# Deformable-convolution network: GpSimd's gathers without TensorE's gate, and h's bias moved to the head of VectorE's slot

**Trace summary.** The page is one execution under the profiler, slowest core; times in us unless marked ns, Lnnn a source line. Parts: engine busy times, 40 slices in busy tenths (PEclk is TensorE's granted clock), DMA queues, the critical chain, the costliest instruction groups (busy, mean ns, idle before and its releaser), DMA issues.

```text
span 1799.0 us, 32197 instructions
## 1 busy us (share of the span) xinstructions
PE 1638.3 (91%) x10144; PEld 924.8 (51%) x10144; DVE 1405.4 (78%) x3450; ACT 963.1 (54%) x1475; POOL 1238.6 (69%) x1159
## 2 busy tenths in 40 slices
PE   2899999999999999999999999999989999997655
PEld 0555564555556465555646555554645555553221
DVE  4347788788878888787888978888887888786664
ACT  4674656566565555555565656646565565533212
POOL 0007777777777777777777777777767777777773
PEclk9999999999999999999999999999999999998666
DMA  7017677878787787778778787777778777777774
GB/s 225 1 55 230 190 246 246 274 244 263 210 278 234 238 269 258 242 221 273 223 257 255 250 268 240 253 210 259 239 230 276 247 254 214 233 232 228 249 217 151
DMA packets 142455, 412.96 MB, mean 230 GB/s; under 512 B 24518, under 2 KB 25030, under 8 KB 142150
## 3 DMA queue, kind: packets, MB, share of 16 engines
q0 software_dynamic: 92160, 302.06, 56.1%
q1 hardware_dynamic: 49814, 106.27, 15.7%
q10 hardware_dynamic: 304, 2.44, 0.6%
HBM read 339.37 MB, written 71.30 MB: 228 GB/s over the span
## 4 chain that ended last, share of the span: by engine, by line
PE 51%; DVE 15%; issue 12%; POOL 8%; ACT 7%; DMA 6%; ACTq 0%; DVEq 0%; POOLq 0%
PE bank L738 19%; POOL sb_rows L319 8%; PE bank L720 8%; PE bank L752 7%; DMA sb_rows<-table,sb_ridx 5%; DVE sb_rows L536 4%; PE bank L711 4%; PE bank L827 4%; DVE sb_val L544 4%; PE bank L727 3%; PE bank L770 3%; ACT sb_split L395 3%; DVE sb_split L577 3%; PE bank L805 3%; DMA sb_diff<-w_off 1%
## 5 line engine op out<-in xcount | busy, mean ns | idle before, releaser
L319 POOL DMA_INDIRECT sb_rows<-table,sb_ridx x1152 | 1236.5, 1073 | 516.2 <-issue 444.8
L536 DVE SCALAR_TENSOR_TENSOR sb_rows<-sb_rows,sb_frac 128x256 f32<-128x256 f32 x1152 | 497.8, 478 | 158.7 <-DMA sb_rows<-table,sb_ridx 153.7
L738 PE MATMUL bank<-sb_split,sb_wg 128*128 128x512 f16 x2304 | 562.5, 391 | 41.7 <-ACT sb_h_sb L421 23.3
L738 PEld LDWEIGHTS bank<-sb_split,sb_wg 128*128 128x128 f16 x2304 | 221.6, 99 | 332.6 <-issue 108.0
L544 DVE SCALAR_TENSOR_TENSOR sb_val<-sb_rows,sb_frac 128x128 f32<-128x128 f32 x1152 | 328.8, 347 | 15.3
L720 PE MATMUL bank<-sb_valT,sb_wd 128*128 128x512 f32 x576 | 322.7, 644 | 0.0
L349 ACT ACTIVATE sb_valT<-bank 128x512 f32<-128x512 f32 x288 | 170.6, 592 | 253.2 <-PE bank L711 252.9
L367 ACT ACTIVATE sb_conv_sb<-bank,sb_bias 128x512 f32<-128x512 f32 x256 | 173.5, 684 | 217.2 <-PE bank L738 178.5
L752 PE MATMUL bank<-sb_fold_sb,sb_conv_sb 128*64 128x64 f32 x4096 | 261.1, 280 | 1.7 <-ACT sb_conv_sb L367 1.6
L752 PEld LDWEIGHTS bank<-sb_fold_sb,sb_conv_sb 128*64 128x64 f32 x4096 | 243.8, 207 | 31.1 <-issue 27.9
L711 PE MATMUL bank<-sb_eye_sb,sb_val 128*128 128x128 f32 x1152 | 182.9, 283 | 69.8 <-DVE sb_val L544 51.1
(11 more groups left out here) (76 smaller groups left out, 1011.6 us busy)
## 6 DMA issues: line engine op xcount, KB each, us to landing
table<-sb_table_sb SPq DMA_DIRECT2D x144, 256.0 KB, 4.3
sb_xs<-x SPq DMA_DIRECT2D x64, 512.0 KB, 8.1
out<-sb_res SPq DMA_DIRECT2D x128, 256.0 KB, 3.9
sb_rows<-table,sb_ridx POOLq DMA_INDIRECT x1152, 4.4
sb_rows<-w_group ACTq DMA_DIRECT2D x2, 1152.0 KB, 14.1
sb_wd<-w_def SPq DMA_DIRECT2D x1, 576.0 KB
sb_w<-w_in SPq DMA_DIRECT2D x1, 256.0 KB
sb_w<-w_out SPq DMA_DIRECT2D x1, 256.0 KB
```

What stands on the lines that cost most here:

```text
L319: pool.indirect_dma_start(out=rows[:, (c % RING) * PER + i, :], out_offset=None, in_=tables[u % 2], in_offset=bass.IndirectOffsetOnAxis(ap ...
L536: op = nc.vector.scalar_tensor_tensor(r[:, 0:2 * CH], r[:, 2 * CH:4 * CH], frac[:, parity, half * PER + i, k, 0:1], r[:, 0:2 * CH], ALU.mu ...
L738: op = nc.tensor.matmul(pair_ps[half][:, :], wg[:, g, k, :], plane(split1[:, g, :], ky + half * HROWS, kx, HROWS), start=k == 0, stop=k == ...
```

**Starting point.**

| what | value |
|---|---|
| median of 3 runs | 1801.58 us (1798.86 to 1802.18) |
| the profiled execution | 1800.93 us |
| its span | 1799.0 us |
| TensorE (PE) busy | 1638.3 us, 91% |
| VectorE (DVE) busy | 1405.4 us, 78% |
| ScalarE (ACT) busy | 963.1 us, 54% |
| GpSimd (POOL) busy | 1238.6 us, 69% |
| L319, gathers on GpSimd | 1152, mean 1073 ns; idle before them 516.2 us |
| L536, first interpolation on VectorE | idle before it 158.7 us, of which 153.7 us until a gather's DMA |
| L738, group convolution on TensorE | idle before it 41.7 us |
| mean granted TensorE clock | 0.964 |

**Task.**

```python
x = x + grouped_conv3x3_then_pixel_shuffle(_gn(x))   # 8 groups of 64 channels; _gn: 32 groups
x = x + block(_gn(x))

# block
out = relu(_bn(_conv1x1(x, conv1_w, conv1_b)))       # h: 512 -> 128 channels
offset = _conv3x3(out, off_w, off_b)                 # 18 offsets for each pixel
out = _deform_conv3x3(out, offset, dconv_w, dconv_b) # 9 taps, bilinear between 4 neighbours
out = _bn(out)
out = relu(_bn(_conv1x1(out, conv2_w, conv2_b)))     # 128 -> 512 channels
```

**Modification.** The wait for `valT_done` ahead of the third gather of a chunk goes, with its semaphore increment, so GpSimd waits inside an image only for a free place in the ring. The wait for shift_done and the small operation that makes h's bias move, in slot 16, from behind the slot's interpolation to ahead of the shuffled addition and the interpolation. The arithmetic is the same.

```diff
@@ GpSimd
                     pool.wait_ge(val_done, count(CHUNKS, t, c - RING + 1))
                     pool.sem_inc(pool_passed, 1)
                     for i in range(PER):
-                        if i == 2:
-                            pool.wait_ge(valT_done, count(CHUNKS, t, c - 2))
-                            pool.sem_inc(pool_passed, 1)
                         pool.indirect_dma_start(
@@ VectorE
                     if a1 and s == SCALE1:
                         scale1()
+                    if a2 and s == SHIFT_SLOT + 1:
+                        bias_of_h()
                     if s - 1 in SHUFFLE and (a1 if s > NEXT_SHUFFLE else a2):
                         if s > NEXT_SHUFFLE:
                             add_shuffled(new, (u + 2) % XBUFS, *SHUFFLE[s - 1])
@@
                     if a2 and s in SCALE2:
                         scale2(SCALE2.index(s))
-                    if a2 and s == SHIFT_SLOT + 1:
-                        bias_of_h()
```

**Outcome.** Run time went down by 0.67%.

| | before | after |
|---|---|---|
| time, median | 1800.22 us (4 runs, 1796.03 to 1802.18) | 1785.18 us (4 runs, 1782.21 to 1788.11) |
| ratio | | 0.9933, 95% interval 0.9907 to 0.9960 |
| profiled execution, its span | 1800.93 us, 1799.0 us | 1782.21 us, 1780.3 us |
| mean granted TensorE clock | 0.964 | 0.974 |

The kernel is 0.67% faster, 12 us by the ratio and 15 us by the medians. The profiled executions lie 18.7 us apart, half as much again as the 12 us, so the two traces overstate the gain. After the change the numbers of the lines shown here are 3 lower: L738 is L735, L827 is L824, L637 is L634, and the bias L624 is L621.

The account below looks back on a forecast made before the run. TensorE, busy 91% of the span, was taken to bound the steady images and GpSimd's gathers only the tail. 1801.6 less 11 (bias) and 3 (tail) gave about 1787.5 us, 1775 to 1799 us in 8 of 10 cases.

Parts of the forecast that it names:

- the wait for h vanishes: Slot 16: with the bias as first item, TensorE's waits for h, 23.3 us in 14 images, should all but vanish.
- TensorE keeps 0.7 us an image of it, 11 us in all: Slot 16: VectorE's differences absorb part; TensorE keeps an estimated 0.7 us an image, about 11 of the 23.3 us.
- the lower bound: Slot 16, images where TensorE already waits for the last difference (8 images, 6.3 us): it keeps about 0.3 us.
- in the steady images dropping the gate buys nothing: Steady images: VectorE may get rows sooner, but TensorE hardly waits for them, so no gain.
- the tail gives 3 us: Last 299 us, at the gathers' pace: about 3 us of GpSimd's 4.3 us of waits at TensorE's signal is gained.
- gathers that collide with VectorE's wide operations: Stretch releasing the table's transposes: lengthened 1 us an image, eating the 14 us, leaving 1803 us; no chance of its own.

Follow-up runs that it names:

- low1 moved: Kernel after, with low1's two subtractions (2.48 us) moved from slot 16 to behind the differences in slot 17: 1782.61 us, ratio to before 0.9932.

**Why the prediction was right in its time and wrong in its reasons.**

**Result against forecast.** The forecast was 1787.5 us, in a range of 1775 to 1799 us; the kernel took 1785.18 us, with a ratio of 0.9933. The time was right, and it was right by luck: 11 us were expected of the moved bias, which gave none that could be measured, and nothing in the steady images of the removed wait, which gave nearly all of the 12 us. The two errors offset each other.

**Main cause.** The kernel is faster because GpSimd's gathers no longer wait for TensorE's transposes. With that wait removed alone and the bias left where it was, the ratio to the kernel before was 0.9936 (0.9897 to 0.9976). With the bias moved alone it was 0.9994 (0.9973 to 1.0014). What counts is that the wait bound: with the wait and its semaphore increment in place but asking for a transpose done long before, the kernel took 1786.50 us, ratio 0.9937. Tied to TensorE more tightly, with the same number of instructions as after the change, it took 1855.17 us, ratio 1.033.

**Step "the wait for h vanishes": right.** These waits, 23.3 us over the run, are gone.

**Step "TensorE keeps 0.7 us an image of it, 11 us in all": wrong.** It kept about 0.2 us. An ordinary image, counted from its first product for h's shift to the next image's, with TensorE at full clock throughout, took 102.1 us before and 101.9 us after. VectorE's stretch in slot 16, from the shuffled addition to the end of the last difference, went from 14.8 to 14.6 us and no further, so TensorE's wait for that difference grew from 6.3 to 31.6 us. The forecast saw this absorption and priced the lower bound, the 0.27 us of the bias taken out of the stretch, rightly. The error was the guess that the other half of the images had slack there. Of the eight images without that wait before, seven had TensorE at half clock in the group convolution before it: TensorE was late, the difference was not early. All 16 images show the wait now. The 0.2 us an image cannot be seen in the time. The traces have a reason that fits: behind the wait for the last difference a half-clock stretch (TensorE granted 1.2 GHz in place of 2.4 GHz) made an image 1.7 us longer (103.6 against 101.9 us, three images after the change), behind the wait for h only 0.7 to 0.9 us (102.8 to 103.0 against 102.1 us, three images with GpSimd's wait removed alone).

**Step "in the steady images dropping the gate buys nothing": wrong, and this is the step that failed.** The gate is GpSimd's wait for TensorE's transposes ahead of a chunk's third gather. With it removed alone the ratio was 0.9936, about 11.5 us. The argument was that TensorE hardly waits for interpolated values directly. But VectorE's waits for rows lie partly inside the stretch from the shuffled addition to h's bias and to the last difference, and there they reach TensorE by another name, as a wait for h. In the kernel before, four images had 0.2 to 1.8 us of such waits in the stretch; TensorE then idled 1.72 to 3.43 us for h, in the other ten steady images 1.27 to 1.61 us. With the gate removed alone the stretch held no such wait in any steady image, and the idle time was 1.26 to 1.47 us in every one; those four images were 6.0 us shorter in sum. Another 4.7 us came from two images with no such wait in the stretch: there GpSimd had begun its gathers behind idle stretches of 4.10 and 2.09 us, and VectorE's waits for rows, 5.1 and 5.2 us in seven waits each, reached TensorE in small parts. Over 180 to 1620 us VectorE waited 100.7 us for rows before, 53.0 us after. The 153.7 us of VectorE's idle time until a gather were on the page before; the forecast asked only whether TensorE waits for the interpolation directly.

**The clock, a term that the sum did not have.** Behind each of those four longer waits TensorE was granted 1.2 GHz in place of 2.4 GHz: nine matmuls of the group convolution that take 2.14 us took 3.28 to 3.79 us. Behind the ten shorter ones half clock came three times, and with the gate removed alone three times in 14. From TensorE's first product for h's shift to that of the last image, that kernel's profiled execution took 12.7 us less than the one before (1513.2 against 1525.9 us) and stood 17.1 us at half clock instead of 34.1 us. At half speed that is 8.5 us of work less lost, but the time won by it is less, as a late TensorE has shorter waits behind. An added filler shows the direction of cause: with five needless transposes in TensorE's wait for h, the kernel before became faster, 0.9963 (0.9948 to 0.9979), with one half-clock stretch behind those waits and not seven. The Trainium skill's "TensorE: Matmul & The Clock Gate", Part 1, says of the array's clock that "the default state is throttled, and activity releases the throttle"; by that rule, the trace agrees, in the clock of 0.50 from 1337.30 to 1340.70 us behind an idle time of 3.43 us.

**Step "the tail gives 3 us": not shown.** GpSimd's last gather ended 145.1 us after the last image's shift product before the change, and 144.1 us after it; with the gate removed alone it was 145.2 us. Of the 4.3 us of waits at TensorE's signal that the forecast counted, 3.4 us lie ahead of that product, and the rest is three gaps of 0.3 us, as they stand between any two gathers. What follows the last gather was 5.0 us shorter in the profile. Of this, 3.8 us is the last image's four output convolutions, at half clock in one trace (2.07 us each) and at full clock in the other (1.12 us). With the bias moved alone and the gate kept they were at full clock too, so this can't be put down to the gate.

**The forecast rival, gathers that collide with VectorE's wide operations: it fell.** Gathers of over 4.8 us next to the differences were in 14 images before and in 3 after, and in 3 with each half of the change alone.

**What stays open.** How the 12 us divide between shorter waits and fewer half-clock stretches is known from one profile of each kernel only, and the one before the change was of an execution with a lower granted clock (0.964) than its runs had on average. The mean granted clock over all runs was 0.969 before, 0.970 with the bias alone, 0.972 with the gate removed and 0.972 with both, which supports a part for the clock and doesn't size it.

**What to carry to other kernels.**

When an engine that isn't the bottleneck waits, look at where in its order the waits fall. With the gate removed alone VectorE had 51 us less of them from 180 to 1620 us, and the kernel took 12.7 us less up to the last image. Of those waits 2.5 us stood inside the stretch that releases TensorE, in four images, and these gave 6.0 us, a clock that stayed up included. Another 10.3 us stood close together in two images and gave 4.7 us. The rest, about 38 us, gave 2.0 us at most. A producer that is held to a consumer's signal further down than the buffer needs loses the lead that would hide its own hiccups; let the buffer alone hold it. And before pricing a wait that is taken away, follow the same engine to its next wait on the same source: here each of two waits that went was replaced by another of 1.4 to 1.9 us. What a half-clock stretch costs seems to depend on it too: in these traces 1.7 us an image where no later wait took it up, 0.7 to 0.9 us where one did.

**What the runs showed of the hardware.**

A wait of TensorE well under 2 us can be followed by half clock, and need not be: before the change it came behind three of ten waits of 1.27 to 1.61 us, and behind all of four from 1.72 to 3.43 us. With GpSimd tied to TensorE's signal at every first gather it began in or just behind each of the twelve waits of 2.9 to 3.9 us, and the mean granted clock fell to 0.958. The place counts as well as the length: after the change it came behind 3 of 14 waits of 1.6 to 2.1 us for the last difference.

A gather's issue on GpSimd mostly takes 0.95 us, but some that begin just ahead of the first of VectorE's three differences take 4.8 to 6.1 us:

```profile
927.37 5.11 POOL L319 DMA_INDIRECT sb_rows<-table,sb_ridx  x1 [0.30 <-issue]
```

This was in 14 images before, in 3 after, and in 14 again with low1 moved, which ran as fast as the kernel after. So here these long gathers set nothing. They began 0.10 to 1.34 us ahead of the first difference, and every one ended 0.8 us behind the last. When a gather begins does not settle it alone: after the change one that began 0.44 us ahead took 5.18 us, and twelve that began 0.44 or 0.45 us ahead took 1.34 or 1.35 us. Those that began among the differences took 0.95 to 1.01 us. What decides was not tested.
